# Batch values turned in two halves, and a later place for the context load

## The chip, the cores and the metric

The kernel runs on one core of one Trainium2 chip. The metric is the device time of one execution in microseconds (us), told as the median over runs. Engines are named as in the profile: PE is TensorE (PEld its weight loads), ACT is ScalarE, DVE is VectorE, POOL is GpSimd, SP is SyncE, which here only issues DMAs. The first core's times in the profile count from the span's start.

## The reference

One layer of gated cross attention and a mixture of experts, over 16 batches of 128 x 512 values, with layer norms between. Cut to what matters:

```python
x = x + tanh(g_xattn[0]) * xattn(layernorm(x), ctx_2048, ctx_2048, gamma)
x = x + tanh(g_ffn[0]) * ffn(layernorm(x), ...)

# xattn: q, k, v are [16, 128, 512]; 8 heads of 16 rows; keys and values are both the context
qk = einsum('bhdq,bhdl->bhql', qh, kh) * 16 ** -0.5
ret = einsum('bhql,bhdl->bhdq', softmax(qk, axis=-1), vh)

# ffn, over 16 * 128 tokens of 512: h = x @ down_w + down_b (256 wide); router over 8 experts, the best 2
# of each token; every expert and one shared network are gelu(gelu(h) @ w1 + b1) @ w2 + b2;
# out = (sum of the gated experts + 0.1 * shared) @ up_w + up_b + gelu(x) @ core_w + core_b
```

## The kernel before, in words

The program has an attention part and a part for the feed-forward network, each written out engine by engine, with counting semaphores between. The change touches the attention part and, through one wait, the point where the second part begins.

**Windows and steps.** Attention runs in windows `w` from -1 to 17; those from 4 to 13 are a loop of two windows a turn, the others are written out. A window has 8 steps, counted from 0 in the code, and each step two halves. `pe_jobs(w)` lists PE's work in its order, and ACT's program walks the same list. In window `w` PE does, half a step at a time:
- `nat` of batch `w`: two products into one of two PSUM tiles (`nat`), from which DVE takes the row maxima (`mx<-nat`, one instruction each, 16 a window);
- `st` of batch `w-1`, and in the last step the first of batch `w`: scores, transposed, two products in a half, each into one of three PSUM banks in turn (`ring`); ACT takes the exponential of each (`P<-ring`);
- `pv` of the step before: exponentials times values (`pv<-P,VT`), from which ACT copies sums (`U<-pv`) twice a batch;
- `m`, the maxima turned into a row, twice a batch (ACT: `mrow<-ring`), and `vt`.

**vt** is what the change moves. The context of batch `w` (tile `ct[w%2]`, printed as X) is transposed on PE in two halves of two 128x128 products (line 580); each half takes one bank of `ring`, and ACT copies it in two instructions into `VT` (line 651). The products that read `VT` begin in window `w+1`. A bank is reused after three: `ring_free` makes PE wait for ACT's instruction three places back in the list.

**POOL** splits context and queries into a high and a low half-precision part, merges the sums of batch `w-2`, norms those of `w-3` and splits a sixteenth of the weights. **DVE** puts five small instructions among its maxima: `stats`, `aggr`, `recip` (reciprocals, from tile `dc`, which a DMA brings), `xstats`, `xaggr` (of the merged rows, `statx<-ao` and `mvx<-statx`).

**SP** is one queue in order: an instruction that waits holds everything behind it. `load_ctx(w+2)` waits for the second half of `vt` of batch `w`, since it writes over the same tile.

**The point where the second part begins.** In window 15, between the load of `dc` and that of `xr`, SP runs `in_15`: it waits (`free_hosts`, line 878) for the second half of `vt` of batch 15 and then issues two loads of 1 MB, `XA<-u_rows` (line 1145) and `X<-x_rows` (line 1155), the first group of four normed batches. Behind them in the queue stand `xr`, the reciprocals' store (`den_scratch<-rc`, line 473) and their load back over the partitions (`rd`, line 477) of batch 13. With `rd` POOL makes `att` and `x1` of batch 13 (lines 740, 744); DVE's `xstats` of batch 13 reads that, and behind it on DVE stand the four copies `uf<-Y` (line 1884) of the transposed first group. PE transposes that group in window 16 (line 1340), between the products of batch 15, and multiplies the copies by the router's weights at line 1344.

Of the kernel before, what the change touches and what calls it, by code (L numbers as in the profile page):

```python
# [29 lines left out]
B, D, L = 16, 128, 512  # L30
# [193 lines left out]
def attention(nc, c, keep, sb, ps, sem, x, ctx_kv, gx, gf, gamma, wall, const, ones, x1s, us, sq, sk, sd):  # L224
# [59 lines left out]
    def pe_jobs(w):  # L284
        jobs = []
        for s in range(STEPS):
            t, n = divmod(STEPS * w + s - BEHIND, STEPS)
            before, m = divmod(STEPS * w + s - BEHIND - 1, STEPS)
            for half in range(2):
                if 0 <= t < B:  # L290
                    jobs += [("st", t, n, 2 * half), ("st", t, n, 2 * half + 1)]
                if w < B:
                    jobs.append(("nat", w, 2 * s + half))
                if 0 <= before < B and m % 4:
                    jobs.append(("pv", before, m, half))
                elif 0 <= before < B and half:
                    jobs += [("pv", before, m, 0), ("pv", before, m, 1)]
            if s == 0 and 1 <= w <= B:
                jobs.append(("m", w - 1, 1))
            if s == 1 and w < B:  # L300
                jobs += [("vt", w, 0), ("vt", w, 1)]
            if s == 4 and w < B:
                jobs.append(("m", w, 0))
        return jobs
# [83 lines left out]
    def sync(sp, tail):  # L388
        def stack(ck, b, g, side):

            scr, dst, stored = ((sq, QS[b % 2], t_sq), (sk, KS[b % 2], t_sk))[side]
            ck.wait(stored, b)
            ck.wait(t_ring, b - 2, "st", 4 * g + 3, 3)
            for a in range(2):
                src = scr[ck.index(b)].rearrange("(n a g d) r q -> g a (d r) n q", a=2, g=2, d=DH)[g, a]
                sp.dma_start(dst[HALF * a:HALF * a + K_QK, g, :, :], src).then_inc(t_stk[g][b % 2].sem, 16)  # L396

        def row_of_ones(i):
            for a in range(2):
                r = HALF * a + R_MAX  # L400
                sp.dma_start(KS[i][r:r + 1, :, :, :].rearrange("o g n q -> o (g n q)"), ones[:, 0:QUADS * L]).then_inc(t_one.sem, 16)

        def load_x(ck, b):
            if b == 2:
                sp.wait_ge(t_lead.sem, t_lead.at["qf",])
            else:
                ck.wait(t_pool, b - 2, "qf")
            sp.dma_start(xt[b % 2], x[ck.index(b)]).then_inc(t_x[b % 2].sem, 16)

        def load_ctx(ck, b):  # L410
            if b == 2:
                sp.wait_ge(t_lead.sem, t_lead.at["kl",])
            else:
                ck.wait(t_pool, b - 2, "kl")
            ck.wait(t_ring, b - 2, "vt", 1)
            sp.dma_start(ct[b % 2], ctx_kv[ck.index(b)]).then_inc(t_c[b % 2].sem, 16)

        def load_weights(ck, n):
            ck.wait(t_pool, n - 2, "wlo")
            sp.dma_start(wst[n % 2], wall[:, bass.ds(ck.index(n) * WCH, WCH)]).then_inc(t_wl[n % 2].sem, 16)  # L420

        def body(ck, w):
            b, t, s = w + 1, w - 2, w - 3
            if w < 0:
                load_x(ck, 0)
                for dst, src in ((gate[:, 0:1], gx.partition_broadcast(P)),
                                 (gate[:, 1:2], gf.partition_broadcast(P))):
                    sp.dma_start(dst, src).then_inc(t_gates.sem, 16)
                sp.dma_start(gate[:, 2:3], gamma.partition_broadcast(P)).then_inc(t_gates.sem, 16)
                tail["column table"]()  # L430
                sp.dma_start(cst[:, :], const[:, 0:NCONST]).then_inc(t_cst.sem, 16)
                load_x(ck, 1)
                load_ctx(ck, 1)
            if 0 <= w < B - 2:
                load_x(ck, w + 2)
            if t >= 0:
                ck.wait(t_ev, t, 1)
                for g in range(2):
                    r = DH * (1 - g)
                    sp.dma_start(sd[ck.index(t), 0].rearrange("(j g) q -> g j q", g=2)[g], U[g][r:P:32, :]).then_inc(t_ds.sem, 16)  # L440
            if 2 <= w < B - 1:
                load_weights(ck, w + 1)
            if t >= 0:
                ck.wait(t_ds, t)
                ck.wait(t_dve, t - 1, "recip")
                sp.dma_start(dc[:, :], sd[ck.index(t), 0].rearrange("h (s q) -> (h s) q", s=P // NH)).then_inc(t_dc.sem, 16)
            tail.get((w, "column"), lambda: None)()
            if t >= 0:
                ck.wait(t_pool, t - 1, "x1")
                sp.dma_start(xr[:, :], x[ck.index(t)]).then_inc(t_xr.sem, 16)  # L450
            if 0 <= w < B - 2:
                load_ctx(ck, w + 2)
            if w == 1:
                load_weights(ck, 2)
            if w < 0:
                sp.wait_ge(t_lead.sem, t_lead.at["ql",])
                sp.dma_start(sq[0, :, 0:2], qhl[0][:, :, :]).then_inc(t_sq.sem, 16)
                sp.dma_start(sq[0, :, 2], qhl[0][:, 0, :]).then_inc(t_sq.sem, 16)
                stack(ck, 0, 0, 0)
            elif b < B:  # L460
                for side in (1, 0):
                    scr, hl, high, t_, last = ((sq, qhl, 0, t_sq, "ql"), (sk, khl, 1, t_sk, "kl"))[side]
                    ck.wait(t_pool, b, last)
                    if side == 0 and t >= 0:
                        ck.wait(t_dve, t, "recip")
                        sp.dma_start(sd[ck.index(t), 1].rearrange("h (s q) -> (h s) q", s=P // NH), rc[:, :]).then_inc(t_rs.sem, 16)
                    sp.dma_start(scr[ck.index(b), :, 0:2], hl[b % 2][:, :, :]).then_inc(t_.sem, 16)
                    sp.dma_start(scr[ck.index(b), :, 2], hl[b % 2][:, high, :]).then_inc(t_.sem, 16)
                    if side == 1:
                        stack(ck, b, 0, 1)  # L470
            if b >= B and t >= 0:
                ck.wait(t_dve, t, "recip")
                sp.dma_start(sd[ck.index(t), 1].rearrange("h (s q) -> (h s) q", s=P // NH), rc[:, :]).then_inc(t_rs.sem, 16)
            if t >= 0:
                ck.wait(t_rs, t)
                ck.wait(t_pool, t - 1, "att")
                sp.dma_start(rd[:, :], sd[ck.index(t), 1].unsqueeze(1).broadcast_to([NH, DH, L])).then_inc(t_rb.sem, 16)
            if 0 <= w and b < B:
                stack(ck, b, 0, 0)
            if s >= 0:  # L480
                ck.wait(t_pool, s, "u")
                sp.dma_start(us[ck.index(s)], un[:, :]).then_inc(t_us.sem, 16)
                ck.wait(t_pool, s, "x1t")
                sp.dma_start(x1s[ck.index(s)], ao[s % 2][:, :]).then_inc(t_st.sem, 16)
                tail.get((w, "loads"), lambda: None)()
            if b < B:
                stack(ck, b, 1, 1)
                stack(ck, b, 1, 0)
            if w < 0:
                row_of_ones(0)  # L490
                row_of_ones(1)
                load_weights(ck, 0)
            if w == 0:
                load_weights(ck, 1)
                tail["tables"]()
            if w == 3:
                sp.wait_ge(t_vt.sem, 4)
                tail["spare zeros"]()
                for n in range(3):
                    tail["zeros"](ck, n)  # L500
            if 3 <= w < B:
                tail["zeros"](ck, w)

        def last_x1():
            sp.wait_ge(t_pool.sem, t_pool.at[B - 1, "x1t"])
            sp.dma_start(x1s[B - 1], ao[(B - 1) % 2][:, :]).then_inc(t_st.sem, 16)

        def last_u():
            sp.wait_ge(t_pool.sem, t_pool.at[B - 1, "u"])
            sp.dma_start(us[B - 1], un[:, :]).then_inc(t_us.sem, 16)  # L510

        late["sync"] = last_x1, last_u
        over_windows(sp, body, tail, apart=True)

    def tensor(pe, tail):
# [7 lines left out]
        def body(ck, w):  # L523
            if w < 0:
                return
            for kind, b, *rest in pe_jobs(w):
                i = b % 2
                if kind == "nat":
# [1599 lines left out]
```

## Time and profile before

| | us |
|---|---|
| median of 3 runs | 728.2 (726.26 to 729.48) |
| the profiled execution | 727.5 |
| its span | 725.4 |
| attention, to the last product of line 561 | about 368 |
| one window of the loop | 20.71 |

Busy shares over the span are PE 94%, DVE 72%, ACT 74%, POOL 66%. They are averages over two parts: in the windows of the loop all four stand above 88%. The profiled execution's time is 2.1 us over its span, and 0.7 us under the median. The granted TensorE clock was 0.997 of full speed on average.

### The profile page before, as it was taken

The page shows a single profiled execution, that of the slowest core. Times are in us where ns is not written, and L with a number is a line of the kernel's source. Part 1 is how long each engine was busy: PE and PEld are TensorE (multiplying, and loading weights), DVE is VectorE, ACT ScalarE, POOL GpSimd, SP SyncE. Part 2 cuts the span into 40 slices and gives each one's busy share as a digit, 9 for nine tenths or more (in the row PEclk, how much of TensorE's full clock was granted, in tenths as well). Part 3 has the DMA queues.
Part 4 walks back from the last instruction along what each step waited for, and adds up shares of the span by engine and source line. Part 5 has one row for each costly group of instructions (what it writes and reads, how often), then busy time and mean ns, then how long its engine had stood idle before and what let it go on. Part 6 is the DMA issues. An engine that isn't in the chain of part 4 may idle for free.

```text
span 725.4 us, 20869 instructions
## 1 busy us (share of the span) xinstructions
PE 685.0 (94%) x6101; PEld 372.5 (51%) x6101; DVE 524.1 (72%) x853; ACT 540.3 (74%) x1129; POOL 481.2 (66%) x474
## 2 busy tenths in 40 slices
PE   1799999999999999999999999999999999999998
PEld 0122223223333333222355555688888888888744
DVE  3989999999999999999779667544444444444456
ACT  2399999899999999999885866677667676767411
POOL 3557689888888888895668443156566666666622
PEclk9999999999999999999999999999999999999999
DMA  6655576566556665564155745789888888877487
GB/s 203 203 158 179 182 236 204 170 219 207 190 194 206 218 206 173 198 200 151 54 158 175 271 162 176 218 137 180 118 121 116 129 125 108 106 101 97 53 265 272
DMA packets 136865, 123.98 MB, mean 171 GB/s; under 512 B 70612, under 2 KB 106196, under 8 KB 136792
## 3 DMA queue, kind: packets, MB, share of 16 engines
q1 hardware_dynamic: 121928, 106.58, 51.1%
q0 software_dynamic: 13632, 15.47, 15.2%
q10 hardware_dynamic: 1232, 0.98, 0.4%
q8 instruction: 41, 0.67, 0.4%
q14 instruction: 32, 0.26, 0.1%
HBM read 60.33 MB, written 51.53 MB: 154 GB/s over the span
## 4 chain that ended last, share of the span: by engine, by line
PE 77%; DVE 9%; issue 4%; DMA 3%; ACT 3%; SPq 2%; ACTq 0%; DVEq 0%; POOL 0%
PE EH L1296 27%; PE Y L1296 17%; PE pv L561 14%; PE ring L548 9%; DVE mx L707 6%; PE nat L536 5%; ACT P L632 2%; DVE statx L688 1%; PE ring L580 1%; PE ring L571 1%; SPq L396 1%; DMA k_scratch<-khl 1%; DMA q_scratch<-qhl 1%; DMA dc<-den_scratch 1%; PE Y L1509 0%
## 5 line engine op out<-in xcount | busy, mean ns | idle before, releaser
L707 DVE TENSOR_REDUCE mx<-nat 128x2 f32<-128x1024 f32 x256 | 296.4, 1212 | 22.9 <-PE nat L536 21.9
L632 ACT ACTIVATE P<-ring 128x512 f32<-128x512 f32 x512 | 279.3, 603 | 20.3 <-PE ring L548 10.3
L2092 POOL DMA_INDIRECT y_sums<-ysb,to x84 | 138.4, 1647 | 95.9 <-DVE ysb L2029 82.8
L561 PE MATMUL pv<-P,VT 128*32 128x256 f32 x2048 | 158.7, 394 | 0.4
L536 PE MATMUL nat<-KS,QS 48*128 48x512 f16 x512 | 112.2, 398 | 23.2 <-DMA QS<-q_scratch 13.8
L548 PE MATMUL ring<-QS,KS 49*128 49x512 f16 x512 | 124.5, 393 | 8.7 <-ACT P L632 8.7
L1642 ACT ACTIVATE X<-EH,bcur 128x256 f32<-128x256 f32 x168 | 85.6, 559 | 50.9 <-DVE u L1993 50.5
L1296 PE MATMUL Y<-whi,u 128*128 x672 | 117.1, 273 | 0.5 <-DVE u L1993 0.5
L1296 PE MATMUL EH<-XA,whi 128*128 128x256 f16 x672 | 116.9, 273 | 0.3 <-DMA XA<-g_rows 0.3
L1993 DVE TENSOR_TENSOR u<-X,u 128x512 f16<-128x512 f32 x84 | 57.7, 686 | 78.5 <-ACT u L1648 76.7
L1296 PE MATMUL EH<-XA,wlo 128*128 128x256 f16 x336 | 91.6, 273 | 0.0
L1296 PE MATMUL Y<-wlo,u 128*128 x336 | 91.6, 273 | 0.0
L561 PEld LDWEIGHTS pv<-P,VT 128*32 128x32 f32 x2048 | 44.0, 109 | 92.0 <-issue 44.3
L548 PEld LDWEIGHTS ring<-QS,KS 49*128 49x128 f16 x512 | 32.4, 93 | 113.2 <-ACT P L632 96.4
L1296 PEld LDWEIGHTS Y<-whi,u 128*128 128x128 f16 x672 | 65.7, 98 | 8.8 <-issue 1.3
L1296 PEld LDWEIGHTS EH<-XA,whi 128*128 x672 | 65.7, 98 | 8.6 <-issue 1.0
L2029 DVE TENSOR_TENSOR ysb<-Y,gcur 128x512 f32<-128x512 f32 x42 | 29.0, 691 | 47.2 <-PE Y L1296 47.1
L1648 ACT CAST u<-X 128x512 f16<-128x512 f32 x84 | 51.9, 618 | 7.3 <-ACT X L1642 0.4
L536 PEld LDWEIGHTS nat<-KS,QS 48*128 48x128 f16 x512 | 26.1, 95 | 36.2 <-DVE mx L707 20.5
L1296 PEld LDWEIGHTS Y<-wlo,u 128*128 128x128 f16 x336 | 32.9, 98 | 3.8
L1296 PEld LDWEIGHTS EH<-XA,wlo 128*128 x336 | 32.9, 98 | 3.7
L1656 ACT CAST uh<-Y 128x256 f16<-128x256 f32 x16 | 5.9, 372 | 32.1 <-PE Y L1509 32.1
(266 smaller groups left out, 993.1 us busy)
## 6 DMA issues: line engine op xcount, KB each, us to landing
XA<-in_wall SPq DMA_DIRECT2D x8, 800.0 KB, 4.4
u<-in_wall SPq DMA_DIRECT2D x8, 800.0 KB, 4.4
QS<-q_scratch SPq DMA_DIRECT2D x64, 96.0 KB, 2.5
KS<-k_scratch SPq DMA_DIRECT2D x62, 96.0 KB, 2.2
X<-in_x SPq DMA_DIRECT2D x16, 256.0 KB, 2.9
q_scratch<-qhl SPq DMA_DIRECT2D x16, 256.0 KB, 2.1
xr<-in_x SPq DMA_DIRECT2D x16, 256.0 KB, 3.6
rd<-den_scratch SPq DMA_DIRECT2D x16, 256.0 KB
```

What stands on the lines that cost most here:

```text
L396: sp.dma_start(dst[HALF * a:HALF * a + K_QK, g, :, :], src).then_inc(t_stk[g][b % 2].sem, 16)
L536: m = pe.matmul(nat[k % 2][:, a, :], QS[i][r, g, n, q0:q0 + P], KS[i][r, g, n, :], start=True, stop=True)
L548: pe.matmul(ring[place[key] % 3][:, :], KS[i][r, g, n, lb * P:lb * P + P], QS[i][r, g, n, :], start=True, stop=True).then_inc(t_ring.sem, 1)
L561: m = pe.matmul(pv[32 * j:32 * j + 32, q], VT[i][:, lb, g, j, :], Pb[4 * (s % 2) + j][:, q], start=(lb == 0 and half == 0), stop=(lb == 3) ...
L632: act.activation(Pb[4 * (s % 2) + j][:, :], bank[:, :], ACT.Exp).then_inc(t_use.sem, 1)
L707: dve.tensor_reduce(mx[:, k // 8, :, k % 8], nat[k % 2][:, :, :], AX.X, ALU.max).then_inc(t_max.sem, 1)
L1296: m = pe.matmul(dst, l, r, start=first and n == 0, stop=last and n == 2, skip_group_check=skip)
L1642: m = act.activation(af[j % 2][:, tile, :], EH[j % 2][:, n, s * BLK:(s + 1) * BLK], ACT.Gelu, bias=bcur[:, j % 2, tile:tile + 1], scale=bc ...
L1648: act.copy(ah[j % 2][:, 2 * n:2 * n + 2, :], af[j % 2][:, 2 * n:2 * n + 2, :]).then_inc(t_ah.sem, 1)
L1993: dve.tensor_tensor(al[j % 2][:, 2 * n:2 * n + 2, :], af[j % 2][:, 2 * n:2 * n + 2, :], ah[j % 2][:, 2 * n:2 * n + 2, :], ALU.subtract).th ...
L2029: dve.tensor_tensor(ysb[j % 2][:, :, :], EY[j % 2], gcur[:, j % 4, :].unsqueeze(2).broadcast_to([P, 2, LAT]), ALU.mult).then_inc(t_dve.sem, 1)
L2092: pool.indirect_dma_start(out=ysum[:, :], out_offset=bass.IndirectOffsetOnAxis(ap=to[:, j % 2, a:a + 1], axis=0), in_=ysb[j % 2][:, a, :], ...
```

## The change

The two halves of `vt` go from the end of step 1 to the ends of steps 2 and 6 (the third and the seventh), one in each; and SP issues the load of the next but one context at the end of its window, behind the stacks of keys and queries, in place of behind `xr`.

```diff
@@ pe_jobs
-            if s == 1 and w < B:
-                jobs += [("vt", w, 0), ("vt", w, 1)]
+            if s in (2, 6) and w < B:
+                jobs.append(("vt", w, s // 4))
@@ sync, body(ck, w), behind the load of xr
-            if 0 <= w < B - 2:
-                load_ctx(ck, w + 2)
@@ sync, body(ck, w), behind the stacks of batch w + 1
+            if 0 <= w < B - 2:
+                load_ctx(ck, w + 2)
```

On ACT, at the start of the program (`COPY VT` are the copies of batch 0's turned context, `mrow` its first maxima, `P` the first exponentials), before:

```order
L651 COPY VT<-ring 128x2x4x16 x4
L642 ACTIVATE mrow<-ring 16x128
L604 DMA QS<-mrow 2x8x128
L632 ACT_TABLE_LOAD
L632 ACTIVATE P<-ring 128x512 x8
```

and after:

```order
L651 COPY VT<-ring 128x2x4x16 x2
L642 ACTIVATE mrow<-ring 16x128
L604 DMA QS<-mrow 2x8x128
L651 COPY VT<-ring 128x2x4x16 x2
L632 ACT_TABLE_LOAD
L632 ACTIVATE P<-ring 128x512 x8
```

Two of the four copies now stand behind the maxima, and the table load for the exponentials stands behind those copies.

On PE, in window 15, before: the transposes (L580) between the `pv` of step 1 and the `st` of step 2.

```order
665 L561 MATMUL pv<-P,VT 32x256 x4
666 L580 MATMUL ring<-cst,X 128x128 [waits act_ring,ctx_in1]
667 L580 MATMUL ring<-cst,X 128x128
668 L580 MATMUL ring<-cst,X 128x128 [waits act_ring]
669 L580 MATMUL ring<-cst,X 128x128
670 L548 MATMUL ring<-QS,KS 128x512 [waits act_ring] x2
```

And after, the second half, the one that SP waits for, between steps 6 and 7; the first transpose of the new group (L1340) stands 15 rows further down:

```order
714 L561 MATMUL pv<-P,VT 32x256 x4
715 L580 MATMUL ring<-cst,X 128x128 [waits act_ring]
716 L580 MATMUL ring<-cst,X 128x128
717 L548 MATMUL ring<-QS,KS 128x512 [waits act_ring,max_row_in0]
718 L548 MATMUL ring<-QS,KS 128x512 [waits act_ring]
719 L536 MATMUL nat<-KS,QS 128x512 [waits dve_max]
```

That half has moved by ten halves of a step, nearly to the end of the window.

On SP the rows of window 15 around `in_15` stand as they stood; the `pe_ring` on which the first load waits is the second half of `vt` of batch 15:

```order
235 L446 DMA dc<-den_scratch 128x32 [waits dve_small,den_out]
236 L1145 DMA XA<-u_rows 128x4x512 [waits x1_out,u_out,pe_ring,pool]
237 L1155 DMA X<-x_rows 128x4x512 [waits u_out,x1_out]
238 L450 DMA xr<-in_x 128x512 [waits pool]
239 L473 DMA den_scratch<-rc 128x32 [waits dve_small]
240 L477 DMA rd<-den_scratch 128x1x512 [waits pool,recip_out]
```

Nothing has moved here but the value that is waited for.

## Rows read from the trace of the kernel before

**Rows 1.** Windows, one window of the loop: stretch, its length, busy time by engine, clock
```profile
184.20:204.90 20.70, 19.95 (x201) 6.32 (x198) 19.83 (x22) 19.26 (x41) 18.37 (x22) 1.00 0.62 201
```
**Rows 2.** Timeline of DVE, the same window: start, us, instruction, idle before
```profile
183.67 0.68 DVE L682 BATCH_NORM_STATS2 stats<-X 128x6 f32<-128x512 f32 x1
...
187.64 2.36 DVE L707 TENSOR_REDUCE mx<-nat 128x2 f32<-128x1024 f32 x2 [0.75 <-PE nat L536]
...
204.38 0.68 DVE L682 BATCH_NORM_STATS2 stats<-X 128x6 f32<-128x512 f32 x1
```
**Rows 3.** Timeline of ACT, the same window
```profile
186.51 0.77 ACT L651 COPY VT<-ring 128x128 f32<-128x128 f32 x4
...
188.53 4.04 ACT L632 ACTIVATE P<-ring 128x512 f32<-128x512 f32 x7 [0.25 <-PE ring L548]
```
**Rows 4.** Timeline of DVE and POOL, the norm's hand-over
```profile
192.97 0.17 DVE L692 BATCH_NORM_AGGREGATE mvx<-statx 128x2 f32<-128x6 f32 x1
```
```profile
192.00 1.16 POOL L787 TENSOR_TENSOR qhl<-qf,qhl 128x512 f16<-128x512 f32 x1
193.30 0.22 POOL L747 TENSOR_SCALAR lnx<-mvx 128x1 f32<-128x1 f32 x1
```
**Rows 5.** Timeline of ACT, the program's start
```profile
26.48 1.28 ACT L632 ACT_TABLE_LOAD   x1 [1.21 <-issue]
29.63 4.55 ACT L632 ACTIVATE P<-ring 128x512 f32<-128x512 f32 x8 [1.88 <-PE ring L548]
```
**Rows 6.** Timeline of SP, window 15: the DMAs' issue
```profile
331.44 0.40 SPq L1145 DMA_DIRECT2D XA<-u_rows  x1
...
334.95 0.36 SPq L473 DMA_DIRECT2D den_scratch<-rc  x1
341.93 0.68 SPq L477 DMA_DIRECT2D rd<-den_scratch  x1
```
**Rows 7.** SP's waits, whole span: us in total, times, longest
```profile
SPq L477 <- DMA den_scratch<-rc: 11.8, 5, 6.5
...
SPq L878 <- PE ring L580: 1.7, 1, 1.7
```
**Rows 8.** DMAs to landing: tile u_rows, and the reciprocals' store
```profile
DMA to landing us min/median/max: 6.9/7.1/7.8
```
```profile
den_scratch<-rc SPq DMA_DIRECT2D x16, 16.0 KB, 1.5
```
**Rows 9.** Timeline of PE, windows 15 and 16
```profile
330.71 0.66 PE L580 MATMUL ring<-cst,X 128*128 128x128 f32 x4
```
```profile
343.18 0.64 PE L561 MATMUL pv<-P,VT 128*32 128x256 f32 x8
...
348.56 1.09 PE L1340 MATMUL Y<-cst,XA 128*128 128x128 f32 x8
...
356.57 1.04 PE L1344 MATMUL Y<-uf,rws 128*32 128x512 f32 x8
```
**Rows 10.** Timeline of POOL, and SP's row: from rd to x1
```profile
346.08 1.26 POOL L740 TENSOR_TENSOR ao<-tn,rd 128x512 f32<-128x512 f32 x1
...
366.36 1.27 POOL L740 TENSOR_TENSOR ao<-tn,rd 128x512 f32<-128x512 f32 x1 [8.92 <-DMA rd<-den_scratch]
```
```profile
362.19 0.67 SPq L477 DMA_DIRECT2D rd<-den_scratch  x1
```
**Rows 11.** Timeline of DVE, window 16
```profile
348.80 0.69 DVE L688 BATCH_NORM_STATS2 statx<-ao 128x6 f32<-128x512 f32 x1 [1.96 <-POOL ao L744]
...
349.81 1.29 DVE L1884 COPY uf<-Y 128x512 f32<-128x512 f32 x2
```
**Rows 12.** Windows around the one dip of the clock, columns as in rows 1
```profile
127.40:129.60 2.20, 0.80 (x8) 0.33 (x6) 2.20 (x5) 2.08 (x5) 1.16 (x1) 1.00 0.44 161
130.00:134.00 4.00, 4.00 (x33) 0.83 (x28) 3.04 (x3) 1.55 (x5) 3.49 (x5) 0.58 0.48 151
```
**Rows 13.** Timeline of DVE: the late load of dc
```profile
126.33 0.35 DVE L696 RECIPROCAL rc<-dc 128x32 f32<-128x32 f32 x1 [0.79 <-DMA dc<-den_scratch]
```

## The prediction

> **What bounds the kernel now.** I read the windows view first, then the timelines of single engines over one window, then SP's waits and timeline. In a window of the loop no engine stands alone: PE is busy 19.95 of 20.70 us, DVE 19.83, ACT 19.26, POOL 18.37, at full clock [rows 1]. The reader is to see how little any repair inside a window can bring. DVE's `stats` comes 20.71 us after the one before, and DVE idles 0.75 us once, just behind the block of transposes [rows 2]. ACT idles 0.25 there [rows 3]. POOL is nearly full: its `lnx` starts 0.14 us behind the end of its `qhl` (192.00 + 1.16) and 0.16 behind the end of DVE's `mvx` (192.97 + 0.17) [rows 4]; so the two arrive together, and a faster DVE meets a POOL that has some 0.2 us to give in a window, no more.
>
> Outside the windows it is the hand-over to the second part that matters. SP waited 1.7 us there for the transposes of batch 15 (line 878) [rows 7] and issued the first 1 MB load at 331.44, 0.73 us after these began at 330.71 [rows 6, 9]. That wait is what the diff does not show and the order does.
>
> **The change part by part.** Positions below are given in the time of the profile before.
>
> *Windows.* Nothing is added on any engine: four transposes and four copies a batch, as before, in two places. In one block they cost PE 0.66 and ACT 0.77 us [rows 9, 3], behind which DVE starves for 0.75 and ACT for 0.25. Halves of 0.33 and 0.39 us fit into what the two `nat` tiles and three banks hold. The most that can be won is DVE's idle, 0.75 a window; the least is nothing, if both halves starve DVE for half as long each. ACT is the engine with the least slack there, and its row gives 0.25; POOL allows about 0.2. I take 0.2, for the 14 windows 1 to 14 (in window 0 DVE alone sets the pace): -2.8 us, between 0 and -10.5 (14 x 0.75).
>
> *SP inside the windows.* The context load's issue (0.35 with a gap as large, some 0.65 us) moves ahead of the loads of `x`, the sums' store and `dc`. The context itself has time: POOL asks for it only in the next window, behind three merges of sums. `dc` is what could be late: DVE's `recip` had waited 0.79 us for it once [rows 13], PE then had 0.80 us of work in 2.20, and the clock fell from 1.00 to 0.58 over the next 4 us, 1.7 us lost [rows 12]. In return 256 KB go from behind `dc`, where they delay the key store. I cost it at nothing; if `dc` is late in more windows, each such event costs 0.79 + 1.7, about 2.5 us.
>
> *Start.* ACT runs in order. Before, the exponentials' table load (1.28 us at 26.48) lay in ACT's idle time, and the first `P` at 29.63 had waited for PE [rows 5]. Now two copies stand ahead of it and come only when the second half of batch 0 has been transposed, right ahead of the first `st`. The first `P` comes later by the half block on PE (0.33, at most 0.56 at the low clock), the copies (0.39) and the load (1.28): 2.0 us. PE, which waits for ACT's banks, is late by that, and DVE behind it, less what its two `nat` tiles hide. +1.6, between 0 and +2.0.
>
> *Hand-over.* In window 15 the second half comes behind the `pv` of the fourteenth half step: that starts at 343.18 and takes 0.64 [rows 9]. There, at 343.8, the half block stands now. With 0.43 from its start to SP's issue (0.73 less half of 0.59), the 1 MB load goes out at 344.2 in place of 331.44: 12.8 us later. In SP's queue `den_scratch<-rc` stands behind it, so it goes from 334.95 to 345.7, and the 2.25 MB of loads stand ahead of it either way: before, it was waited for until 341.93, 10.5 us after the first load, against 1.5 us in the usual case [rows 6 to 8]. So `rd` is issued at 344.2 + 10.5 = 354.7. From there to POOL's `att` it took 4.17 us where POOL waited (362.19 to 366.36) [rows 10]: 358.9, against 346.08, where `att` had no wait: +12.8. `statx` of batch 13 followed 2.72 us behind `att` [rows 10, 11]: 361.6. The copies `uf` start 1.01 behind it, and four take 2.58 [rows 11]: they end at 365.2. Line 1344 needs all four and was at 356.57 [rows 9]; now 365.3: **+8.7**. PE stands still behind it, in order, the rest of batch 15's products included, and what follows keeps its distances. The transposes at 348.56 wait too, for XA at 344.2 + 6.9 = 351.1 [rows 8], 2.5 us, but that is hidden: from them to line 1344 PE has 8.0 us, so it would be there at 359.1, before 365.3. If only that counted, the step would cost 2.5; if `rc` lands with the 7.8 us of the slowest load, 2.3 less than I say; so it lies between +2.5 and +8.7, and I take 8.7, since the 10.5 has a row with the same bytes ahead.
>
> *Clock.* PE has nothing to do from 359.1 to 365.3. In rows 12, 1.4 us of lost work were followed by the low level, 1.2 GHz for most of 4 us, and 1.7 us lost. I take +1.5, between 0 and +3.4 (twice). The Trainium skill ("TensorE: Matmul & The Clock Gate", section "What's actually happening") says that a throttled clock is the default and that activity releases it; rows 12 agree, with 1.00 before and 0.58 after, and by that rule the dip must come. Without rule and row the sum would be 1.5 less.
>
> Sum: -2.8 + 0 + 1.6 + 8.7 + 1.5 = **+9.0** us. The profiled execution took 727.5 (span 725.4 and 2.1 around it), which gives 736.5. The median of the runs shown is 0.7 higher, so I put the new median at 728.2 + 9.0 = 737.2.
>
> **Rivals.** An effect of 0.5% is 3.6 us; below that I call it no change.
>
> *The late loads are covered.* Then `rc` is not held by the loads ahead of it: it lands after the usual 1.5 us [rows 8], `rd` goes out at 347.3, `att` at 351.5, the copies end at 357.8, and only XA's 2.5 us remain, with no dip: 2.5 + 1.6 - 2.8 = +1.3, **729.5**. For it: 16 KB need no bandwidth. Against it: the 6.5 us that SP waited [rows 7].
>
> *The windows win more, and the kernel is faster.* The place is DVE's idle behind the block; the price is up to 0.75 us in each of 14 windows. With the hand-over as I have it (11.8 us with start and clock) it decides only from 0.84 a window, more than there is. With the loads covered (4.1 us) it decides from 0.29; at 0.75 it gives 4.1 - 10.5 = -6.4, **721.8**. Against it: POOL's 0.2 a window [rows 4].
>
> *The context load makes `dc` late as well.* Two to three events of rows 12 and 13, 2.5 us each, on top of the forecast: about +6, **743**. For it: DVE will ask for `dc` up to 0.75 us sooner, and SP can be 0.65 later. Against it: 256 KB less in that stretch.
>
> *The change does not do what it says* (the halves don't move): the order excludes it.
>
> **Chances and range.** Forecast (731.8 to 741) 0.76; loads covered, no change, 0.09; faster 0.04; late `dc` on top (741 to 746) 0.11. The bounds of single terms give the forecast's edges: 2.3 less at the hand-over, 1.5 without the dip and 1.6 less at the start give 731.8; no gain in the windows and a second dip's share give 741 and more. The range, 731 to 743.5, leaves out some 0.15. Faster by over 0.5%: 0.04; within: 0.09; slower: 0.87.
>
> **What would show it.** Window starts of `stats` 20.5 apart in place of 20.71, DVE's 0.75 gone. ACT's table load at 30 us, directly ahead of the first `P`. SP's L1145 some 12 us after window 15's `dc`, and a wait at L878 of about 14 us; POOL's `ao<-tn,rd` of batch 13 waiting over 10 us for `rd`; DVE's `statx` behind it; PE idle ahead of line 1344 for some 6 us and a clock under 1.00 behind that. From there to the end no difference. I am wrong if `att` of batch 13 comes without a wait, if line 1344 comes less than 5 us late against the last maxima of window 15, or if `dc` holds DVE in several windows.

## The result, and the profile after

| | before | after |
|---|---|---|
| median, us | 728.04 (726.26 to 729.48, 4 runs) | 744.92 (739.05 to 747.27, 4 runs) |
| ratio | | 1.0208, 95% interval 1.0176 to 1.0240 |
| profiled execution, us | 727.5, span 725.4 | 743.2, span 741.1 |
| granted clock, mean | 0.997 | 0.986 |

The kernel is 2.1% slower. The forecast had the side right and the size too small: 737.2 was said, 7.7 us too little, and 744.9 lies above the range, which ended at 743.5. The medians differ by 16.9 us; the ratio gives less, 15.1 us (12.8 to 17.5 by its interval), and times 728.2 it is 743.3, at the range's edge.

The ledger of the 15.7 us between the two spans is read from one instruction that comes once a window, DVE's `stats`. Timeline of DVE and of PE, after: start, us, instruction, idle before. The rows are the `stats` with which windows 1 and 2 begin, those of the window that answers to [rows 2], and the first PE row of the new part.

```profile
36.45 0.68 DVE L682 BATCH_NORM_STATS2 stats<-X 128x6 f32<-128x512 f32 x1
62.85 0.68 DVE L682 BATCH_NORM_STATS2 stats<-X 128x6 f32<-128x512 f32 x1
...
190.02 0.68 DVE L682 BATCH_NORM_STATS2 stats<-X 128x6 f32<-128x512 f32 x1
206.05 4.62 DVE L707 TENSOR_REDUCE mx<-nat 128x2 f32<-128x1024 f32 x4 [0.31 <-PE nat L536]
210.59 0.68 DVE L682 BATCH_NORM_STATS2 stats<-X 128x6 f32<-128x512 f32 x1
...
390.63 1.48 PE L1340 MATMUL EH<-cst,XA 128*128 128x128 f32 x12
```

| stretch | before, us | after, us | more | said |
|---|---|---|---|---|
| to window 1's first `stats` | 35.22 | 36.45 | +1.2 | +1.6 |
| window 1 (`stats` to `stats`) | 22.12 | 26.40 | +4.3 | -0.2 |
| windows 2 to 13 (`stats` to `stats`) | 250.58 | 250.78 | +0.2 | -2.4 |
| from window 14's first `stats` to the PE row above (before: 376.80) | 68.88 | 77.00 | +8.1 | +8.5 |
| from there to the end | 348.60 | 350.47 | +1.9 | +1.5 (the clock) |

**Start**, as said: on ACT the second pair of copies, then the table load, then the first exponential, without a gap. Timeline of ACT, after, answering to [rows 5].

```profile
29.59 0.43 ACT L651 COPY VT<-ring 128x128 f32<-128x128 f32 x2 [4.56 <-PE ring L580]
30.04 1.28 ACT L632 ACT_TABLE_LOAD   x1
31.33 4.03 ACT L632 ACTIVATE P<-ring 128x512 f32<-128x512 f32 x8
```

The load ends at 31.32 and the exponential starts 0.01 later. The Trainium skill ("ScalarE: Activation LUTs", section "What ACT_TABLE_LOAD costs") adds a drain of about 1.38 us to the load's 1.28; this trace has the 1.28 and no drain; an estimate with that page's drain would make the start 1.4 dearer.

**Window 1**, not said at all. Timelines of PE and ACT, and of SP, after:

```profile
45.12 0.39 PE L548 MATMUL ring<-QS,KS 49*128 49x512 f16 x2 [1.95 <-DMA QS<-mrow]
```
```profile
37.73 0.53 ACTq L604 DMA_DIRECT2D QS<-mrow  x1
```
```profile
32.88 0.50 SPq L408 DMA_DIRECT2D X<-in_x  x1
33.42 0.43 SPq L420 DMA_DIRECT2D XA<-in_wall  x1
34.34 0.34 SPq L465 DMA_DIRECT2D k_scratch<-khl  x1
34.73 2.92 SPq L466 DMA_DIRECT2D k_scratch<-khl  x1
46.24 0.81 SPq L396 DMA_DIRECT2D KS<-k_scratch  x2
```

PE waits for 4 KB of maxima that ACT had sent 7.4 us earlier. SP had issued, before ACT did, 800 KB of weights and 384 KB of keys, at 33.42 to 34.73. Before, SP stood at `load_ctx` until the transposes of that window were done: the same rows were

```profile
31.47 0.50 SPq L408 DMA_DIRECT2D X<-in_x  x1
39.94 0.33 SPq L416 DMA_DIRECT2D X<-in_ctx_kv  x1
40.31 0.43 SPq L420 DMA_DIRECT2D XA<-in_wall  x1
```

and the maxima, issued at 36.45, were ahead of those loads. The windows view shows what came of it; after, columns as in [rows 1].

```profile
36.00:40.00 4.00, 4.00 (x29) 0.61 (x25) 2.45 (x4) 1.74 (x4) 0.36 (x2) 1.00 0.10 26
40.00:44.00 4.00, 3.17 (x36) 0.85 (x34) 3.49 (x3) 3.40 (x8) 3.56 (x7) 1.00 0.86 333
46.00:54.00 8.00, 8.00 (x59) 1.85 (x53) 5.27 (x5) 5.61 (x12) 4.68 (x2) 0.57 0.31 98
```

The DMAs nearly stand still (share 0.10), then work off the backlog (333 GB/s), PE falls idle, and the clock is 0.57 for 8 us, mostly its lower level, 1.2 GHz. The maxima travel on ACT's queue and the loads on SP's. PE's wait for the maxima ended at 45.1; the weights, by their 11.2 us to landing, were in at 44.6. The DMA view by queue tells when the maxima moved: from 37.8 to 43.5 us it has packets of SP's queue alone (q1), and from 43.5 to 44.6 all 18 of ACT's (q10). Its numbers are packets, MB and share of the 16 engines' time.

```profile
q1 hardware_dynamic: 570, 1.13, 51.8%
```
```profile
q10 hardware_dynamic: 18, 0.00, 1.7%
```

The Trainium skill ("DMA: Bandwidth & Descriptors", section "Queues, rings and completion order") says that each DMA engine takes turns between the queues it has work for, a packet at a time. This trace agrees with it from 43.5 on, where packets of both queues move in the same 1.1 us; it did not spare the 4 KB the 5.7 us before, in which 1.13 MB of SP's went and none of theirs. No view shows where they stood meanwhile. That they waited for the 800 KB is what the experiment below shows.

**Windows 2 to 13.** In a quiet window the repair works: DVE's one idle stretch behind `nat` is 0.31 in place of 0.75, and from 190.02 to 210.59 are 20.57 us in place of 20.71. But `dc` is late. Timeline of DVE, after, answering to [rows 13]: the two long waits for it; two more are of 0.21 and 0.25.

```profile
110.81 0.35 DVE L696 RECIPROCAL rc<-dc 128x32 f32<-128x32 f32 x1 [1.94 <-DMA dc<-den_scratch]
...
154.71 0.35 DVE L696 RECIPROCAL rc<-dc 128x32 f32<-128x32 f32 x1 [1.58 <-DMA dc<-den_scratch]
```

The windows with these two, 4 and 6, took 23.71 and 21.95 us, the others of 4 to 13 between 20.42 and 20.73. The kernel before had long windows of its own, 4 and 5, with 21.42 and 22.65 us.

**Hand-over.** Timelines of SP, POOL, DVE and PE, after, in the order of the chain, answering to [rows 6, 10, 11, 9]:

```profile
334.75 0.35 SPq L446 DMA_DIRECT2D dc<-den_scratch  x1
349.05 0.40 SPq L1145 DMA_DIRECT2D XA<-u_rows  x1
...
351.26 0.47 SPq L471 DMA_DIRECT2D den_scratch<-rc  x1
358.11 0.68 SPq L475 DMA_DIRECT2D rd<-den_scratch  x1
```
```profile
362.39 1.27 POOL L740 TENSOR_TENSOR ao<-tn,rd 128x512 f32<-128x512 f32 x1 [11.54 <-DMA rd<-den_scratch]
```
```profile
365.10 0.69 DVE L688 BATCH_NORM_STATS2 statx<-ao 128x6 f32<-128x512 f32 x1 [13.11 <-POOL ao L744]
...
366.11 2.48 DVE L1884 COPY uf<-Y 128x512 f32<-128x512 f32 x4
```
```profile
354.69 1.06 PE L1340 MATMUL Y<-cst,XA 128*128 128x128 f32 x8 [0.82 <-DMA XA<-u_rows]
...
366.94 3.61 PE L1344 MATMUL Y<-uf,rws 128*32 128x512 f32 x8 [4.09 <-DVE uf L1884]
```

SP waits 13.8 us (14 were said), `ao` 11.5, `statx` 13.1, and PE 4.1 ahead of line 1344 (6 were said). The chain is the one that was written down.

### The profile page after: what moved, and what is told of

Read it like the earlier page. It is cut to its first block, busy times and chain, and to the rows that moved or that the text cites. A ratio compares the mean times of both kernels' runs of the same rounds, so it can differ in the third digit from the quotient of the medians.

```text
span 741.1 us, 20869 instructions
## 1 busy us (share of the span) xinstructions
PE 690.9 (93%) x6101; PEld 375.1 (51%) x6101; DVE 528.6 (71%) x853; ACT 542.4 (73%) x1129; POOL 481.9 (65%) x474
## 4 chain that ended last, share of the span: by engine, by line
PE 65%; DMA 8%; DVE 8%; POOL 7%; issue 6%; SPq 3%; ACT 3%; POOLq 0%; ACTq 0%; DVEq 0%
PE EH L1296 25%; PE Y L1296 15%; PE pv L561 10%; PE ring L548 7%; PE nat L536 4%; DVE mx L707 3%; DMA QS<-mrow 2%; DMA dc<-den_scratch 1%; ACT P L632 1%; DMA den_scratch<-rc 1%; POOL wlo L801 1%; DMA q_scratch<-qhl 1%; PE ring L580 1%; POOL whi L797 1%; SPq L396 1%
## 5 line engine op out<-in xcount | busy, mean ns | idle before, releaser
L707 DVE TENSOR_REDUCE mx<-nat 128x2 f32<-128x1024 f32 x256 | 298.2, 1215 | 22.5 <-PE nat L536 20.7
L548 PE MATMUL ring<-QS,KS 49*128 49x512 f16 x512 | 122.5, 396 | 11.6 <-ACT P L632 9.3
L740 POOL TENSOR_TENSOR ao<-tn,rd 128x512 f32<-128x512 f32 x16 | 20.6, 1287 | 21.4 <-DMA rd<-den_scratch 21.4
```

The lines of the kernel that those rows point to most:

```text
L548: pe.matmul(ring[place[key] % 3][:, :], KS[i][r, g, n, lb * P:lb * P + P], QS[i][r, g, n, :], start=True, stop=True).then_inc(t_ring.sem, 1)
L707: dve.tensor_reduce(mx[:, k // 8, :, k % 8], nat[k % 2][:, :, :], AX.X, ALU.max).then_inc(t_max.sem, 1)
L740: done(pool.tensor_tensor(ao[i][:, :], tn[:, :], rd[:, :], ALU.mult))
```

## The experiments

All are timed beside the kernel before, whose medians were 728.3 (first four), 728.2 (next four), 728.6 (next three) and 729.3 (last one). `turned(w)` gives the steps of the two halves; it adds lines, so that line 561 of before is 565 here, and so on.

| halves and context load | us | ratio, 95% |
|---|---|---|
| window 15 only | 737.12 | 1.0122 (1.0090 to 1.0155) |
| windows 0 and 1 only | 735.06 | 1.0085 (1.0058 to 1.0113) |
| windows 2 to 14 only | 726.18 | 0.9974 (0.9956 to 0.9992) |
| context load alone | 733.92 | 1.0068 (1.0045 to 1.0091) |
| context load alone, weights of window 1 last | 728.45 | 0.9999 (0.9978 to 1.0020) |
| window 15 only, group loads behind `rd` | 729.55 | 1.0026 (1.0008 to 1.0044) |
| whole, weights of window 1 last | 737.68 | 1.0140 (1.0118 to 1.0161) |
| whole, both repairs | 729.62 | 1.0024 (1.0003 to 1.0045) |
| windows 2 to 14, `dc` ahead of weights | 740.46 | 1.0166 (1.0138 to 1.0194) |
| windows 2 to 14, steps 2 and 3, old context load | 761.40 | 1.0471 (1.0435 to 1.0506) |
| windows 2 to 14, zeros later | 723.45 | 0.9937 (0.9914 to 0.9960) |
| zeros later alone | 724.87 | 0.9948 (0.9927 to 0.9968) |

### The change cut into its places

```diff
-    turned = lambda w: (1, 1)                  # before
+    turned = lambda w: (2, 6) if w == B - 1 else (1, 1)
```

> Only window 15 has the two halves (third and seventh step); every other window turns its values in one block in its second step and loads the context at the old place. My theory (the hand-over alone carries the loss, through one chain of SP: the 1 MB loads wait for the second half, the reciprocals' store and the load rd stand behind them): +8 us against before, 736, with POOL's ao of batch 13 waiting over 10 us for rd and line 1344 starting about 366 us - the loss seen in the whole change was 8.1 there. Rival (the late loads are covered, and the 8 us in the whole change come from its other windows' disorder): +1 to +3 us, with ao of batch 13 waiting less than 4 us.

Measured 737.12, +8.8: my theory, the rival is out. The mechanism stands in the same rows, timelines of SP and POOL in this kernel:

```profile
344.05 0.40 SPq L1149 DMA_DIRECT2D XA<-u_rows  x1
...
353.04 0.68 SPq L479 DMA_DIRECT2D rd<-den_scratch  x1
```
```profile
357.24 1.27 POOL L744 TENSOR_TENSOR ao<-tn,rd 128x512 f32<-128x512 f32 x1 [11.41 <-DMA rd<-den_scratch]
```

Here line 1344 of before starts at 361.78, not at the 366 that I wrote: that figure was the whole change's, whose window 15 began 5 us later.

```diff
+    turned = lambda w: (2, 6) if w < 2 else (1, 1)          # and the late context load for w < 2
```

> Only windows 0 and 1 have the two halves and the late context load; the rest is as before. Theory A (start and a DMA backlog): the table load ahead of the first exponential costs 1.2 us, and in window 1 the 4 KB of maxima (QS<-mrow) land behind about 1.2 MB of loads that SP, no longer held by a wait, has issued in a row; PE then idles about 2 us and its clock falls; window 1 is 26.4 us in place of 22.1. Sum +5.5, 733.7. Rival B (window 1 is late because of what the start left, not of a backlog, and gets back to 22.1 once the loop has settled): +1 to +2, 729.5, with stats of batch 2 at 58.5 us. Before, stats came at 57.34; after, at 62.85.

Measured 735.06, +6.7, theory A and somewhat more: the `stats` that ends window 1 comes at 63.27 (not 58.5), and the windows behind it do not give that back.

```diff
+    turned = lambda w: (2, 6) if 2 <= w < B - 1 else (1, 1)  # and the late context load for w >= 2
```

> Windows 2 to 14 have the two halves and the late context load; windows 0, 1 and 15 are as before, so the start, window 1 and the hand-over cost nothing. Theory A (the windows' own gain of 0.15 us each is eaten by a late dc in two of them, as the whole change's trace shows): 728 +- 1.5, stats mostly 20.5 us apart, and one or two windows of 22 us or more behind a recip that waits over 1 us for dc. Rival B (the late dc came only from the disorder of window 1): no window over 21 us behind the fourth, and 725 to 726, 2 to 3 us faster than before.

Measured 726.18, 1.9 to 2.1 us faster. The median lies just under A's range and just above B's. Its trace has what A says: three waits for `dc` of over 0.5 us, and two windows, 4 and 6, of 23.5 and 23.2 us. So `dc` can be late without the disorder of window 1; but the profiled run, at 728.5, was one of this kernel's slowest, and how often `dc` is late in the others isn't shown. Timeline of DVE, the two over 1 us:

```profile
104.37 0.35 DVE L700 RECIPROCAL rc<-dc 128x32 f32<-128x32 f32 x1 [1.74 <-DMA dc<-den_scratch]
...
148.47 0.35 DVE L700 RECIPROCAL rc<-dc 128x32 f32<-128x32 f32 x1 [1.42 <-DMA dc<-den_scratch]
```

By the medians the three parts sum to 8.8 + 6.7 - 2.1 = 13.4 of the 16.9 us, by the ratios to 13.2 of 15.1. What is left over, 2 to 3.5 us, is no more than the four intervals together allow.

### SP alone, and the backlog of window 1

```diff
-            if 0 <= w < B - 2:                 # behind xr
-                load_ctx(ck, w + 2)
+            if 0 <= w < B - 2:                 # behind the stacks
+                load_ctx(ck, w + 2)
```

> The values stay in one block in the second step in every window; only SP's context load is at the window's end. Theory A (the late dc and window 1's backlog come from the split, since it is the wait for the second half that paced SP): 728 +- 1, window 1 at 22 us, no dc wait over 0.8 us. Rival B (both come from SP's move, since the context load with its wait stood between SP's first loads and the key store): window 1 at 26 us and one or two windows with a dc wait over 1 us, 732 to 735. The hand-over is as before in both: ao of batch 13 without a wait of over 2 us.

Measured 733.92, +5.6, rival B in its time: the move of one load, with no transposition moved, makes most of the loss at the front. In its trace window 1 is 24.87 us and PE waits 1.63 us for the maxima. B's late `dc` isn't there: one wait in these windows, of 0.80, where before had one of 0.79. The profiled run, at 730.3, was among this kernel's fastest (729.57 to 737.20), so its trace shows less than the median has. Then the suspected cause was taken away, first in the whole change:

```diff
@@ sync
-            if w == 1:
-                load_weights(ck, 2)            # ahead of the keys' store
...
+            if w == 1:
+                load_weights(ck, 2)            # behind the stacks
             if 0 <= w < B - 2:
                 load_ctx(ck, w + 2)
```

> The whole change, with one load moved: in window 1 the 800 KB of weights (XA<-in_wall) are issued at the window's end, behind the stacks, in place of ahead of the keys' store. Theory A (the maxima's 4 KB land late because the loads issued in a row stand ahead of them): PE's wait for QS<-mrow in window 1 falls from 1.95 to under 0.5 us, window 1 from 26.4 to 23 at most, the whole 2 to 4 us faster than the whole change: 741 to 743 against 744.9. Rival B (the DMAs' standstill between 36 and 40 us alone makes the maxima late, whatever is queued): no change, 744 to 746, the wait stays at 2 us.

Measured 737.68, 7.2 us less than the whole change by the medians and 5.0 by the two ratios: theory A's mechanism, above its price of 2 to 4. PE doesn't wait for the maxima, window 1 is 21.54 us, and the stretch that had the low clock has none. Windows view, and SP's timeline, of this kernel:

```profile
40.00:44.00 4.00, 4.00 (x46) 1.19 (x42) 3.72 (x4) 3.88 (x9) 3.56 (x7) 1.00 0.54 188
46.00:54.00 8.00, 8.00 (x84) 2.39 (x86) 7.10 (x7) 7.66 (x17) 4.67 (x2) 1.00 0.22 59
```
```profile
42.46 0.81 SPq L398 DMA_DIRECT2D KS<-k_scratch  x2
```

In eight us PE runs 84 instructions here against 59, and the keys are back 3.8 us sooner. The keys' lateness was not the cost: before, they were loaded at 46.29, as late as the 46.24 of the whole change, in a window of 22.12 us. The DMAs stand still in this kernel too (share 0.15 from 36 to 40), so the standstill alone is not the cause; what is queued behind it is. The same repair with the context load alone:

> As the kernel in which only the context load is at the window's end and the values stay in one block (733.9 us, 5.6 over before, where its one trace showed 2.8 more in window 1), with the 800 KB of weights of window 1 issued at that window's end. Theory A (the backlog of window 1, and the clock behind it, is all that the later context load costs): 728.3 +- 1, window 1 at 22 us. Rival B (the later context load costs in other windows too, which the trace did not catch): 730 to 732.

Measured 728.45, ratio 0.9999: within its interval, 1.5 us to each side, the backlog is all that the later context load costs. Rival B isn't wholly out: the profiled run, at 731.5 one of the slower, has waits for `dc` of 1.13 and 1.33 us, and its window 5 took 24.91, where before took 22.65.

### The hand-over's chain

```diff
@@ sync, window 15
-            tail.get((w, "column"), lambda: None)()      # ahead of xr
...
+            tail.get((w, "column"), lambda: None)()      # behind rd
```

> As the kernel with the halves in window 15 alone (737.1 us, 8.8 over before), but SP issues the two 1 MB loads of the new group behind the load rd in place of ahead of xr, so neither the reciprocals' store nor rd stands behind the wait for the second half. Theory A (all of the cost beyond XA's own lateness comes through SP's queue, by rc and rd): +2.5 us against before, 730.8; POOL's ao of batch 13 again without a long wait, the transposes of the group start at about 351. Rival B (the transposes' own lateness is what counts, or DVE's copies wait for something else): it stays at +6 to +9, 734 to 737.

Measured 729.55: 7.6 of the 8.8 us are gone, theory A. The transposition and the group's loads are as late as before the repair; only `rc` and `rd` no longer stand behind them. SP, POOL and PE:

```profile
334.44 0.34 SPq L474 DMA_DIRECT2D den_scratch<-rc  x1
336.11 0.67 SPq L478 DMA_DIRECT2D rd<-den_scratch  x1
343.97 0.39 SPq L1149 DMA_DIRECT2D XA<-u_rows  x1
```
```profile
345.70 1.28 POOL L744 TENSOR_TENSOR ao<-tn,rd 128x512 f32<-128x512 f32 x1
```
```profile
350.01 1.06 PE L1344 MATMUL Y<-cst,XA 128*128 128x128 f32 x8 [1.21 <-DMA XA<-u_rows]
```

XA's own lateness is then worth 1.3 us, against the 2.5 that I gave it. Both repairs together:

> The whole change with both repairs: in window 1 the 800 KB of weights issued at the window's end, and in window 15 the two 1 MB loads issued behind the load rd. Theory A (the ledger adds up: a backlog in window 1, the reciprocals held in SP's queue at the hand-over, and windows that gain as much as the late dc takes): the kernel with the first repair took 737.7, the second gave 7.6 back in the kernel with window 15 alone (737.1 to 729.5), so 730.1, between 728.5 and 731.5, slower than before only by the start and XA's lateness. Rival B (the repairs overlap, or the clock takes some more at the hand-over): 733 or more.

Measured 729.62, 0.5 from the forecast: the two repairs add up (7.2 and 8.1 us) and leave 1.0 us, of which the interval leaves the size open.

### The late dc, and the windows' own gain

```diff
@@ sync, windows 2 to 14
-                load_weights(ck, w + 1)
-            if t >= 0:
-                ... dc
+            if t >= 0:
+                ... dc
+                load_weights(ck, w + 1)
```

> As the kernel with the halves and the late context load in windows 2 to 14 only (726.2 us), but SP issues the load of dc ahead of the window's 800 KB of weights. Theory A (dc is late because the weights stand ahead of it, in the windows where stores of zeros crowd the queue too): no recip waits over 0.5 us for dc, windows 4 and 6 fall from 23.5 and 23.2 to under 21, and the time to 722, between 720.5 and 723.5. Rival B (SP is held at dc by the sums' store, and the weights then start later by that wait): the weights come late, POOL waits for them, 726 or more.

A miss: 740.46, 14 us slower than without this edit. No `dc` wait exceeds 0.72 us, but the windows take 22 us each. The chain is SP's again. Its waits (us in total, times, longest), this kernel, then the one without the edit:

```profile
SPq L110 <- DMA k_scratch<-khl: 44.3, 10, 5.4
```
```profile
SPq L110 <- DMA k_scratch<-khl: 22.2, 10, 5.2
```

The 800 KB now stand between `dc` and the keys' store, and SP waits twice as long for that store, ahead of everything of the window's second half. PE shows it, between 60 and 345 us, in its wait for the queries; without the edit there is none in the same view.

```profile
PE nat L540 <- DMA QS<-q_scratch: 15.1, 11, 2.9
```

Rival B's "726 or more" covers the time, but not by its mechanism: POOL has no wait for the weights in that stretch.

> Windows 2 to 14 turn the values in halves in the third and fourth step, with the context load at its old place behind xr; windows 0, 1 and 15 as before. Theory A (what the windows win comes of the halving, since each half fits in what the maxima's two tiles and the banks hold): windows 20.5 us apart in place of 20.7, as with the third and seventh step, and the time 726 or less. Rival B (it comes from the distance between the halves, or from the context load leaving SP's way): windows at 20.7, 728.

A miss of both: 761.40. I had left the context load at its old place and moved what it waits for, from the second step to the fourth. SP's wait for it, this kernel (before it was 14.2 us in 11 times, a row shown below):

```profile
SPq L110 <- PE ring L584: 62.9, 13, 8.8
```

So it says nothing about the distance between halves, but it shows why the change moves the context load at all.

```diff
@@ sync
             if w == 3:
                 sp.wait_ge(t_vt.sem, 4)
+            if w == B - 2:
                 tail["spare zeros"]()
                 for n in range(3):
                     tail["zeros"](ck, n)
```

> The halves and the late context load in windows 2 to 14 only (726.2 us), and the six stores of zeros that crowd the end of window 3 moved to the end of window 14. Theory A (window 4's dc is late because the context load and the zeros stand ahead of it in the DMAs; the window took 23.5 us): no wait for dc over 0.5 us in window 4, that window near 21, and 723.5 to 725. Rival B (dc is late in window 4 from the 800 KB of weights issued just ahead of it, which is so in every window): window 4 still over 22.5 us and 726 +- 1.

Measured 723.45, theory A: window 4 takes 20.43 us in place of 23.5, without a wait for `dc`. One late `dc` of over 0.3 us is left, in window 6, which takes 22.01:

```profile
145.15 0.35 DVE L701 RECIPROCAL rc<-dc 128x32 f32<-128x32 f32 x1 [1.64 <-DMA dc<-den_scratch]
```

> The kernel before with only the six stores of zeros moved from the end of window 3 to the end of window 14. It shows what the last kernel owes to that move and what to the halves. Theory A (in the kernel before, dc was late in windows 4 and 5 from those stores: 0.7 and 1.9 us longer windows): no wait for dc over 0.3 us, 725.5 to 726.5. Rival B: no change, 728 +- 0.7.

Measured 724.87, a little better than A: windows 2 to 13 all take 19.6 to 20.7 us and no `recip` waits. The edit moves five stores, not six: window 3 keeps the one of its own. So of the 5.2 us that the best kernel gains, 3.8 are the zeros'. The traces place 2.7 of them in windows 4 and 5; 0.7 more lie in window 2, ahead of the stores, where the edit changes nothing, and are unexplained. The 1.4 that the halves add on top are within the two intervals, and what shows a gain of the halves, together with the later context load, is the kernel with windows 2 to 14 alone (ratio below 0.9992). DVE's idle behind `nat` points the same way: 0.75 in a window of this kernel, 0.27 in the one above.

```profile
184.21 2.36 DVE L712 TENSOR_REDUCE mx<-nat 128x2 f32<-128x1024 f32 x2 [0.75 <-PE nat L541]
```
```profile
216.98 4.62 DVE L712 TENSOR_REDUCE mx<-nat 128x2 f32<-128x1024 f32 x4 [0.27 <-PE nat L541]
```

## Why the prediction was right in its side and wrong in its size

- **Windows, -2.8.** A quiet window gained 0.15, where 0.2 was said, and the kernel with windows 2 to 14 alone gained 2.1. In the whole change nothing of it was left: the late `dc`, below, took it.
- **Start, +1.6.** 1.2 in the trace. Right.
- **SP inside the windows, "I cost it at nothing".** This step failed, twice. I looked at what the moved load stands in front of in a window of the loop, not at what SP does where its wait had been the longest. The 7.9 us that SP stood at `load_ctx` in window 1 held back 1.2 MB until ACT's maxima were on their way. With the wait gone they went first: 4.3 us in the trace, where -0.2 was said, and 5.0 to 7.2 us by the repair. The row that would have told it is in [rows 7]'s view and I read that view only for window 15. SP's waits, before:

```profile
SPq L110 <- PE ring L580: 14.2, 11, 7.9
```

  I let it pass as a removed wait, which costs nothing; but it had set the order of transfers.
- **The late `dc`**, a rival with 0.11 and 2.5 us an event, came on top: waits of 1.94 and 1.58 us, windows 3.1 and 1.4 us over 20.6. The mechanism was as described. By my own signs it speaks against me, since I had named "if `dc` holds DVE in several windows", and it did in two. The 744.9 lies in the band of this rival, 741 to 746, but partly by luck: its price, 4.5 us in two windows, is about what window 1 cost in the trace, which I had not seen.
- **Hand-over, +8.7.** +8.1 in the trace, +8.8 with window 15 alone, and the repair of the named queue took 7.6 back. The steps were off in parts that cancel: 9.1 us from XA's issue to `rd`'s in place of 10.5, and line 1344 does not need all four copies: it starts 0.83 us behind the first's start and then goes at their pace, ending 4.4 us behind it. XA alone is worth 1.3, not 2.5.
- **Clock, +1.5.** The dip that I named came, and its price is inside the +8.1: the granted clock was 0.50 while line 1344 went at the copies' pace. The 1.9 us behind it, near enough to 1.5 by luck, are another dip, 29 us before the end. Windows view, after:

```profile
366.94:370.60 3.66, 3.66 (x10) 0.82 (x11) 3.41 (x9) 0.00 (x0) 3.38 (x7) 0.50 0.07 28
712.20:715.60 3.40, 3.40 (x10) 1.50 (x11) 1.25 (x4) 0.26 (x1) 2.03 (x3) 0.51 0.93 312
```

  From 680 us to the end PE was busy 55.8 us, against 53.9 for the same work before, from 666.2. Four of the experiments' traces (context load alone, window 15 with the group loads behind `rd`, both repairs, and steps 2 and 3) have a dip to about 0.50 at the same place, 28 to 29 us before their end; the others and the kernel before don't. So it comes and goes, and no run ties it to the change. The dip in window 1 was in no term at all.
- **Open:** whether the whole costs more than its three parts (2 to 3.5 us, within the intervals), and why `dc` is late in some windows and not in others.

## What to carry to other kernels

A wait in a DMA queue is also a gate: before removing or moving one, list every transfer that it held back, in every window and above all in the first ones, and ask which small, urgent transfer of another engine they will now stand in front of. A large load that waits for a late event belongs behind the small stores and loads that others wait for; here that alone was worth 7.6 us at the hand-over. And a repair inside a window can be tested in the windows where nothing else hangs on it: halving in windows 2 to 14 gained 2 us where the same edit everywhere lost 15 to 17.

## What the runs showed that I had not expected

- The core's DMAs nearly stand still near 36 to 40 us in all the kernels (share 0.10 after, 0.15 with the backlog's repair, and 4 GB/s from 36 to 38 before), with loads outstanding: `X<-in_x`, issued at 31.47 before, landed after 8.3 us. They don't rest: they work through one small load in tiny pieces. DMA view, before, 36 to 38 us:

```profile
DMA packets 222, 0.01 MB, mean 4 GB/s; under 512 B 222, under 2 KB 222, under 8 KB 222
```

  The packet records of every trace here have exactly 512 packets of 32 bytes, all of them between 33.9 and 42.2 us, and from 35.3 to 38.0 before (36.9 to 39.9 after) no other packet starts. That is the 16 KB of `rbb<-in_rb`, the router's bias spread over all partitions, issued at 30.99 before and landed 8.1 us later. What was issued shortly before or behind it came late. Why 16 KB hold up the other loads, and what the kernel gains without them, no run shows.
- A wait of 1.95 us on PE was followed by 8 us at a granted clock of 0.57, and window 1 was 4.3 us longer; the repair that removed the wait was worth 5 to 7 us.
- Five stores of zeros at the end of one window cost the kernel before 3.8 us, most of it one and two windows later, where `dc` was late.
